# A graph-network kernel on Trainium2: its count stage with 12 instead of 14 columns of destinations for each pair of tiles

**Profiler page.** How to read it: one execution, slowest core, us unless ns; L and a number is a source line. 1 busy time by engine, 2 the same in 40 slices (tenths; PEclk the granted TensorE clock), 3 DMA queues, 4 the chain that set the end, 5 groups by cost and what they waited for, 6 DMA issues and landing times.

```text
span 2978.8 us, 51816 instructions
## 1 busy us (share of the span) xinstructions
PE 2133.5 (72%) x13727; PEld 1824.7 (61%) x13728; DVE 1620.0 (54%) x4446; ACT 534.8 (18%) x1565; POOL 1643.3 (55%) x1623
## 2 busy tenths in 40 slices
PE   2999798976667666666766653777777777777774
PEld 1444487964556655556656643777777777677774
DVE  7999765655434434333433453555555555555556
ACT  3777833321000000000000011111111111111102
POOL 0000000003777777777777737777777777777760
PEclk7999799988676667676666665555555555555555
DMA  3000000016222222222222223222222222222210
GB/s 60 0 0 0 0 1 1 0 43 180 57 58 60 59 59 58 61 58 58 60 59 58 55 75 77 72 71 73 72 74 77 75 72 72 72 71 72 60 43 22
DMA packets 184795, 163.51 MB, mean 55 GB/s; under 512 B 136958, under 2 KB 151019, under 8 KB 184747
## 3 DMA queue, kind: packets, MB, share of 16 engines
q0 software_dynamic: 51584, 107.40, 15.1%
q1 hardware_dynamic: 133163, 55.53, 7.5%
HBM read 146.00 MB, written 16.82 MB: 55 GB/s over the span
## 4 chain that ended last, share of the span: by engine, by line
POOL 40%; PE 23%; issue 18%; DVE 7%; DMA 4%; PEld 3%; ACT 3%; SPq 0%; DVEq 0%; POOLq 0%; ACTq 0%; PEldq 0%
POOL arena L568 22%; POOL arena L586 17%; PE ps L1627 7%; PE ps L1721 6%; PEld ps L1563 3%; PE ps L1563 3%; DMA arena<-tab,idx_two 3%; PE ps L1722 2%; PE ps L1519 1%; PE ps L1602 1%; ACT arena L669 1%; DVE arena L1243 1%; DVE arena L791 1%; DVE arena L1334 1%; ACT arena L641 1%
## 5 line engine op out<-in xcount | busy, mean ns | idle before, releaser
L568 POOL DMA_INDIRECT arena<-tab,idx_two x806 | 775.7, 962 | 955.5 <-issue 949.4
L586 POOL DMA_INDIRECT arena<-tab,idx_two x806 | 865.8, 1074 | 291.0 <-issue 283.4
L1519 PE MATMUL ps<-arena 128*128 128x128 f32 x3224 | 682.3, 385 | 345.0 <-DMA arena<-tab,idx_two 243.6
L1519 PEld LDWEIGHTS ps<-arena 128*128 128x128 f32 x3224 | 603.5, 283 | 424.1 <-issue 424.1
L1721 PE MATMUL ps<-arena 128*128 128x128 f32 x1660 | 639.5, 489 | 96.0 <-DVE ps L1353 48.0
L942 DVE TENSOR_SCALAR arena<-wide,rel 128x256 f32<-128x256 f32 x806 | 252.6, 387 | 559.4 <-PE ps L1519 559.3
L1721 PEld LDWEIGHTS ps<-arena 128*128 128x128 f32 x1660 | 445.2, 328 | 112.3 <-issue 109.5
L1722 PEld LDWEIGHTS ps<-arena 128*128 128x128 f32 x1660 | 453.5, 333 | 0.0
L1722 PE MATMUL ps<-arena 128*128 128x4 f32 x1660 | 354.7, 284 | 0.0
L1627 PE MATMUL ps<-arena 128*128 128x350 bf16 x806 | 265.7, 479 | 20.3 <-ACTq L654 15.4
L1243 DVE TENSOR_SCALAR arena<-wide,rel 128x256 f32<-128x256 f32 x806 | 253.3, 351 | 2.8
(11 more groups left out here) (233 smaller groups left out, 1859.3 us busy)
## 6 DMA issues: line engine op xcount, KB each, us to landing
arena<-tab,idx_two POOLq DMA_INDIRECT x1612, 2.5
arena<-dst_lo_row SPq DMA_DIRECT2D x31, 832.0 KB
tab<-arena SPq DMA_DIRECT2D x25, 512.0 KB, 2.6
arena<-in_edge_attr_dram SPq DMA_DIRECT2D x30, 208.0 KB
arena<-in_dst_dram SPq DMA_DIRECT2D x4, 338.0 KB
out_dram<-X SPq DMA_DIRECT2D x2, 576.0 KB
tab<-arena SPq DMA_DIRECT2D x2, 528.0 KB, 3.8
WR<-in_L_gnn_W_rel_dram SPq DMA_DIRECT2D x1, 512.0 KB, 4.6
```

The lines of the kernel that those rows point to most:

```text
L568: pool.indirect_dma_start(out=xg[:, k, :], out_offset=None, in_=tab2, in_offset=bass.IndirectOffsetOnAxis(ap=idx_two[:, s, k:k + 1], axis= ...
L586: pool.indirect_dma_start(out=xg3[s][:, k, :], out_offset=None, in_=tab3, in_offset=bass.IndirectOffsetOnAxis(ap=idx_two[:, s, k:k + 1], a ...
L1519: return pe.matmul(acc[:, bass.ds(b * P + w * P, P)], one, xg[:, k, :], start=False, stop=False, skip_group_check=True)
```

**Timings so far.**

| what | value |
|---|---|
| profiled execution | 2980.62 us |
| its span | 2978.8 us |
| count stage: first and last store begin | 65.9 us, 338.8 us |
| busy in 150 to 200 us: PE | 48.74 us |
| the same: DVE | 46.16 us |
| the same: ACT | 36.09 us |
| granted clock in 150 to 200 us | 1.00 |
| granted clock over the span | 0.659 |

**Task.**

```python
_s = randint((50000,), 0, 3125); _d = randint((50000,), 0, 3125); _loop = arange(3125)
src = concatenate([_s, _d, _loop]); dst = concatenate([_d, _s, _loop])
_o = argsort(dst); src, dst = src[_o], dst[_o]
edge_index = stack([src, dst])
h = maximum(_layernorm(x), 0.0)
x = x + L0(h, edge_index, ...)                 # segment_sum(h[src] @ W * norm, dst), gated by a GELU
h = maximum(_layernorm(x), 0.0)
x = x + (h + 0.5 * segment_sum(h[src], dst) / maximum(deg, 1))
h = maximum(_layernorm(x), 0.0)
x = x + L2(h, ...)                             # one weight matrix for each edge type
h = maximum(_layernorm(x), 0.0)
x = x + L3(h, ...)                             # attention over the edges
return x
```

**Modification.** One constant becomes smaller. A pair of tiles then covers the 12 destinations from its first one on. The wide one-hots have 300 instead of 350 columns for each tile (1200 instead of 1400 elements for four tiles), the two wide multiplies of a pair have 300 columns, and a store has 25 x 12 instead of 25 x 14 elements. The numbers of instructions, the narrow multiply and the waits stay as they are.

```diff
 NP = K // 2
-W = 14
+W = 12
 HI = 25
 BW = HI * P
```

**Effect.** New time over old: 0.9962, so close to no change.

| | before | after |
|---|---|---|
| median of the same round of runs | 2975.5 us | 2964.86 us |
| lowest to highest | 2971.27 to 2980.93 us | 2961.07 to 2966.48 us |
| span of the profiled execution | 2978.8 us | 2963.9 us |
| first store begins | 65.9 us | 65.0 us |
| last store begins | 338.8 us | 326.7 us |

The ratio is 0.9962 with a 95% interval of 0.995 to 0.9973: 11.3 us faster (8.0 to 14.9). The stretch from the first store to the last is 11.1 us shorter, 272.9 against 261.8 us, so the gain is made in the count stage.

A forecast was written before the change was run, and what follows sets the result against it. ScalarE's chain of stores was taken as the bound: 0.044 us less for each of 403 stores, 17.5 us, with one or two microseconds possible besides, put at 18 us. Forecast 2961 us, between 2951 and 2971 us.

The forecast's parts named there:

- The bound, ScalarE's stores and not TensorE or VectorE: Count stage: ScalarE's chain of 403 stores sets the time; TensorE and VectorE shrink too and do not take over.
- The price of an element, 0.87 ns: ScalarE's stores: 50 of 350 elements fewer at 0.87 ns each, 0.044 us a store, 17.5 us over 403 stores.
- That the gaps between stores, with their semaphores and register load, keep their length: ScalarE between stores: gaps of about 0.17 us, 0.40 us once a chunk where the loop turns, stay unchanged.
- The sum: Whole kernel: 17.5 us from shorter stores, perhaps one or two microseconds more, gain put at 18 us.
- one or two microseconds back from less crowding: Count stage: where TensorE or VectorE now slow or hold up a store, their smaller work returns one or two microseconds.
- The risk that TensorE loses its full clock, its multiplies take twice as long and the stage grows by 90 us: Count stage: TensorE, waiting more, becomes the bound, kernel at 3070 us; strongest way to slower, slower in all given 0.04.
- The weaker miss, a store that costs by its 25 short runs: ScalarE's stores: cost follows the 25 short runs more than the elements, gain only some 8 us; no chance of its own.

**Why the prediction had the direction, the bound and the range right, and sized the gain too large.**

The kernel became 11.3 us faster (ratio 0.9962, 0.995 to 0.9973). The main cause: the count stage is a chain of 403 stores on ScalarE, each waiting for the one before it, and the change made a store 0.041 us shorter (mean 490 to 449 ns), 16.5 us in all, of which 5.3 us came back as idle time ahead of the stores. With the store alone cut to 12 columns the kernel was 9.2 us faster (ratio 0.9969); with one-hots and multiplies alone cut to 300 columns it was not faster at all (ratio 1.0, 0.9991 to 1.001).

- **The bound, ScalarE's stores and not TensorE or VectorE: right.** It was read from the steps, not from the shares. The chain of waits put 72% of the stretch on TensorE's wide multiplies and 16% on the stores; PE was busy 48.74 of 50 us. What spoke for ScalarE was that the steps of a chunk add up on ScalarE alone: eleven of 0.655 us, one of 0.691 and one of 0.919 us make 8.8 us, the whole chunk, while TensorE waited for ScalarE once a chunk, and a store began 1.3 to 2.5 us after its multiplies were done. It was a near thing: with the store alone cut, TensorE's wide multiplies ran without waiting for any store, at 8.45 us a chunk, against 8.82 us in the kernel before and 8.46 us in the changed one. Without the narrower multiplies there was nothing more to gain.
- **The price of an element, 0.87 ns: right within 6% in the mean, and in part by luck.** The mean store lost 0.041 us for 50 elements, 0.82 ns each, the shortest 0.042 us (462 to 420 ns). But the single stores differ by the place of their first column modulo 16: most lost about 0.05 us, those at 3 lost 0.14 us, those at 5, 6 and 7 lost nothing, and those at 14 took 0.03 us longer. That the mean came out near a price for each element rests on how this input's columns are spread. The Trainium skill, ScalarE: Activation LUTs, section "What ACT_TABLE_LOAD costs", gives an activation with immediate scale and bias as 186 ns and 0.833 ns for each element. By that page's figures the estimates are 478 ns for 350 elements and 436 ns for 300. The trace agrees at 350, with a median of 478 ns, and is 9 ns below at 300, with 427 ns.
- **That the gaps between stores, with their semaphores and register load, keep their length: the step that failed.** A gap is what is left when the longer of two paths is over. The sequencer loads the next base while the store runs, 0.274 us, and with the arithmetic around it needs 0.60 us from one store to the next. Under stores of 0.46 us and more that was hidden: the step was the store and 0.165 us. Of the changed kernel's stores 256 of 403 take 0.42 to 0.44 us, and such a store is followed after 0.602 us in place of 0.585, unless it is the eighth or the last of its chunk. The eighth store of a chunk and the last one have longer sequencer paths, which bound them before the change too: 0.691 and 0.919 us before, 0.688 and 0.920 after, no gain in two steps of thirteen. That is 61 steps that keep their length, some 2.5 us, and 341 that lose 0.032 us (0.655 to 0.623) and not 0.041, some 3 us: together about the 5.3 us. With stores of 10 columns the floor was plain: 0.38 and 0.43 us both gave 0.602, and 12.3 of another 18.2 us of store time came back as idle time. With the bases of four pairs loaded by one instruction, steps that had lost their load fell to 0.59 us, and steps whose load had grown by 0.63 us grew by 0.64 us.
- **The sum.** 17.5 us from the store (measured 16.5), nothing lost in the gaps (measured 5.3 us lost), one or two microseconds back from less crowding (none seen; the stores by themselves, with the multiplies left wide, have the same mean of 450 ns). Forecast 18 us, measured 11.3 (8.0 to 14.9). The forecast of 2961 us is 4 us under the measured 2964.86 us, and the kernel before was itself 4 us lower in these runs than the 2979.33 us that it started from, which hides about half of the miss in the gain.
- **The risk that TensorE loses its full clock, its multiplies take twice as long and the stage grows by 90 us: the first part came, the second did not.** The granted clock of the stage fell from 1.00 to between 0.81 and 0.84 (0.76 to 0.82 with one-hots and multiplies alone cut), in both kernels with narrow multiplies, which wait for a store at the turn of a chunk (0.98 us in the timeline); it stayed at 1.00 where the multiplies were left wide. But the multiplies did not take longer. In the changed kernel's fifth to eleventh pairs, which are not held up by a store, TensorE took 0.587 us from one pair to the next where the granted clock was 0.50 (104 steps) and 0.587 us where it was 1.00 (71 steps). Why is open. The 90 us fit nothing in the rows either: had these 0.587 us doubled, 403 pairs would have taken some 470 us, against a stage of 273 us.
- **The weaker miss, a store that costs by its 25 short runs: not the cause here.** The shortest stores lost their 42 ns for two columns, and the gain was 11.3 us and not 8. The column at which the runs begin does matter, though; see the last section.

**What to carry to other kernels.**

When an instruction on the critical engine gets shorter, ask what its sequencer does meanwhile: register loads and address arithmetic for the next one set a floor under each step, here 0.60 us beside stores of 0.42 us, and steps that are longer than the instruction and its usual gap are on that floor already and will gain nothing. Test it in the trace by plotting step against duration: here a slope of one was the instruction and a flat part the sequencer. And where two engines feed each other through a ring of buffers, the chain of waits can run over either; add up the steps of each engine over one turn of the loop, and cut one engine's share at a time. That also shows how near the next bound is: here TensorE's, 0.37 us a chunk behind ScalarE's.

**What the runs showed of the hardware.**

- The time of a byte-wise store from PSUM depends on its first column, which here comes from the input. Sorted by that column modulo 16 (worked out from the destinations), a store of 14 columns took 0.56 us at 3 and 15, 0.51 to 0.53 us at 5 and 13, 0.49 to 0.51 us at 6 and 12, and 0.46 to 0.49 us elsewhere; a store of 12 columns 0.50 to 0.53 us at 5 and 15, 0.49 to 0.51 us at 6 and 14, 0.47 to 0.48 us at 7 and 13, and 0.42 to 0.44 us elsewhere. That the first column's place decides is seen in the two profiled executions, and the kernels with the store alone cut and with four bases to a load have the same times at the same places; why is open.
- A load of four neighbouring values of a row in SBUF into ScalarE's registers took 0.31 to 0.32 us where the first value's index divides by four (16 loads) and 0.90 to 0.92 us where it does not (46 loads); one of a single value took 0.274 us in the median, wherever it lay. TensorE's sequencer loads four from another row, always from such an index, in 0.335 us. Only the index was varied, by the loop; that the address in SBUF is what counts was not tested.
- TensorE took 0.587 us for a pair's two multiplies of 300 columns and one of 25 at a granted clock of 0.50 and at 1.00 alike. The wide multiplies read every fourth element of the one-hots.
- Steps at a fixed place of the unrolled loop body (behind the eighth store, 0.69 us; the tenth, once loads were taken out) and at its turn (0.92 us) are the same within 5 ns for stores of 14, 12 and 10 columns.
